# Attention state kept as diagonal 32x32 blocks: the update in four column groups, the product with the queries in four tiles

## The chip, the cores and the metric

One core of a Trainium2 chip runs the kernel. The metric is the device time of one execution in microseconds (us), the median over several runs. TensorE (PE in the profile) multiplies matrices, and the loading of its stationary operand is shown as an engine of its own, PEld. DVE is VectorE, ACT is ScalarE, POOL is GpSimd, SP issues most of the DMA.

## The reference, cut to what matters

A block of two layers over x of shape 2 x 2048 x 256: chunked linear attention with 16 heads of 16 channels, then a mixture of 32 experts with 6 picked for each row, and a shared expert. All of it is float32. What the change touches is the attention:

```
kv = jnp.einsum('bhncd,bhnce->bhnde', kc, vc)          # 16x16 for each head and chunk
kv = jnp.cumsum(kv, axis=2)                             # the state, summed over earlier chunks
inter = jnp.einsum('bhncd,bhnde->bhnce', qc, kv)        # queries times state
s = jnp.einsum('bhncd,bhnmd->bhncm', qc, kc)            # scores within a chunk, masked
intra = jnp.einsum('bhncm,bhnmd->bhncd', s, vc)
o = (inter + intra)
```

## The kernel before, in words

The program has two parts, one after the other. `phase_a` does the layer norms, the attention, the router and the sending of rows to their experts' regions in memory (`dispatch`, on POOL). `phase_b` first computes part of the shared expert while POOL sends the last rows, and then runs a loop over 224 tiles of 128 rows through the experts.

`phase_a` walks over 8 spans of 256 tokens of each of the two batch entries. The first and the last span are written out, the six between them are run by a loop with two spans in its body. A span has four units u = 0..3, one for each batch entry b = u % 2 and each half t = u // 2 (128 tokens). The kernel computes with chunks of 128 tokens instead of 64, which gives the same sum. Each engine runs its own list of work in a fixed written order and waits on semaphores. In a span TensorE's order is: scores of unit 0, some values and the logits' transposition, scores of unit 1, then `outputs(0)`, `add_state(0)`, `scores(2)`, `outputs(1)`, `add_state(1)`, `scores(3)`, `outputs(2)`, `add_state(2)`, `mean_squares(0)`, the transposition of the next input, `outputs(3)`, `add_state(3)`, and then the projections of the next span with the rest of this one in between (`spread_rms` is the part that waits for the head norm).

- `scores` (L932) multiplies keys and queries of eight pairs of heads, four at a time in tiles of 32 rows, into the four banks of `pg`. There is one copy of `pg`, so the scores of a unit wait until DVE has masked those of the unit before (`mask_scores`, L737, two instructions into `sT`, semaphore `s_masked`).
- `outputs` gives for each half f of the heads one product of the masked state `kvm` with the queries `qT` (L947, 128 rows by 128 columns, mostly zeros outside the 16x16 blocks of the heads), and adds eight products of `vz` and `sT` onto it (L952, four column groups of 32, twice), in the bank `b` of `po`.
- `add_state` adds keys times values to the state in `pkv` (L965): for each f the full 128x128 product of 8 heads' keys with 8 heads' values. Of it only the blocks on the diagonal are wanted.
- `mask_state` on DVE (L746) copies the state out of `pkv`, times `kvmask`, which is the scale on the 16x16 diagonal blocks and zero elsewhere. It reads and writes 2 x 128 columns.

DVE's order in a span is: masks of the scores with `mask_state` behind them, and between these the 19 small steps of the routing of the span before (`add_bias`, `group_scores`, `pick_groups`, `pick_experts`), each waiting for the last; the first span has none. Then come `invert_rms` (L751), on which `spread_rms` (L984) waits, and the rest. ACT squares the finished outputs (L575) when the second unit of a batch entry is done, and `mean_squares` (L974) waits for it.

A float32 product stands in the trace as two records of each kind, PE and PEld, for each matmul of the source.

Of the kernel before, what the change touches and what calls it, by code (L numbers as in the profile page):

```python
# [11 lines left out]
ALU = mybir.AluOpType  # L12
# [3 lines left out]
P = 128  # L16
B, L, D = 2, 2048, 256
T = B * L
H, DK = 16, 16
# [12 lines left out]
SCALE = DK ** -0.5  # L32
# [29 lines left out]
def moe_block_kernel(nc, x, wq, wk, wv, wo, fq1_w, fq1_b, fq2_w, fq2_b, fk1_w, fk1_b, fk2_w, fk2_b,  # L62
# [9 lines left out]
    with ExitStack() as ctx:  # L72
# [69 lines left out]
        route = {name: have[name] for name in ROUTE_NAMES}  # L142

        phase_a(nc, ctx, sb, sem, sems, locals())
        phase_b(nc, ctx, sb, sem, sems, locals())


def bc(ap, axis, n):

    ap = ap.unsqueeze(axis)  # L150
    shape = list(ap.shape)
    shape[axis] = n
    return ap.to_broadcast(shape)


def apart(eng, sem, value, passed):


    eng.wait_ge(sem, value)
    eng.sem_inc(passed, 1)  # L160
# [100 lines left out]
def phase_a(nc, ctx, sb, sem, sems, g):  # L261
# [4 lines left out]
    gu_loaded, sh_loaded, router_cols, passed = (  # L266
        g[k] for k in ("gu_loaded", "sh_loaded", "router_cols", "passed"))
# [3 lines left out]
    with ExitStack() as own:  # L271
        def t2(name, shape, dt=F32):
            return [sb(f"{name}{b}", shape, dt, own) for b in range(2)]

        def t1(name, shape, dt=F32):
            return sb(name, shape, dt, own)
# [1 line left out]

        ones128 = t1("ones128", [P, P])
        hblock = t1("hblock", [P, 8, DK])  # L280
        kvmask = t1("kvmask", [P, P])
        hsrc = t1("hsrc", [P, 2, B * HEADROWS])
        hexp = t1("hexp", [B * HEADROWS, 2, P])
        cmask = t1("cmask", [P, P])
        pair_on = t1("pair_on", [P, 2])
# [22 lines left out]
        qT = t2("qT", [P, 2, SPAN])  # L308
        qz = t2("qz", [P, 2, 2, SPAN])
        vz = t2("vz", [P, ST, PAIRS, 3, DK])  # L310
        ktok = t2("ktok", [P, ST, 2, P])
        sT = t2("sT", [P, 2, 4, 2, P])
        kvm = t2("kvm", [P, 2, P])
        sq = t2("sq", [P, 2, SPAN])
        rms = t1("rms", [B * HEADROWS, SPAN])

# [16 lines left out]
        pkv = own.enter_context(nc.psum_tensor("pkv", [P, 2, 2 * P], F32))  # L333
        pr = own.enter_context(nc.psum_tensor("pr", [P, 512], F32))
        po = own.enter_context(nc.psum_tensor("po", [P, 2, 512], F32))
# [22 lines left out]
        s_masked = sem("s_masked")  # L358
        kv_ready, kvm_made, o_ready, oT_made = (sems(n) for n in ("kv_ready", "kvm_made", "o_ready", "oT_made"))
# [19 lines left out]
        UNITS = ST * B  # L379
# [290 lines left out]
        def _(dve):  # L670
            n = 0

            def link(ins):
                nonlocal n
                n += 1
                ins.then_inc(R["route_step"], 1)
                dve.wait_ge(R["route_step"], n)
# [1 line left out]

            dve.wait_ge(consts_made, 1)  # L680
            link(nc.vector.tensor_copy(rep16[:], bc(ident[0:DK, 0:DK], 1, 8)))
            link(nc.vector.tensor_scalar(kvmask[:], hblock[:].rearrange("p h d -> p (h d)"), SCALE, None, ALU.mult))
            for f in range(2):
                link(nc.vector.tensor_copy(
                    hsrc[:, f, :].rearrange("p (b h) -> p b h", b=B)[:, :, 8 * f:8 * f + 8],
                    bc(hblock[:, :, 0], 1, B)))
            link(nc.vector.tensor_reduce(pair_on[:], hblock[:, :, 0].rearrange("p (r a) -> p a r", a=2), AX_X, ALU.add))
            link(nc.vector.tensor_copy(first_row[:], first_i[:]))
            link(nc.vector.tensor_copy(next_row[:], first_i[:]))
            link(nc.vector.tensor_copy(g["part_f"][:], g["part_i"][:]))  # L690
# [51 lines left out]
            def mask_state(i, u):  # L742

                b = u % 2
                dve.wait_ge(kv_ready[b], ST * i + u // 2 + 1)
                nc.vector.tensor_tensor(kvm[b][:], pkv[:, b, 0:2 * P].rearrange("p (f e) -> p f e", f=2),  # L746
                                        bc(kvmask[:], 1, 2), ALU.mult).then_inc(kvm_made[b], 1)

            def invert_rms(i):
                dve.wait_ge(rms_made, i + 1)  # L750
# [32 lines left out]
            def one_span(i, p, first, last):  # L783
# [6 lines left out]
                if not last:  # L790
                    input_scale(i + 1)
                mask_scores(i, 1)
                mask_state(i, 0)
                add_bias()
                mask_scores(i, 2)
                mask_state(i, 1)
                group_scores()
                mask_scores(i, 3)
                mask_state(i, 2)
                pick_groups()  # L800
                pick_experts()
# [38 lines left out]
        def _(pe):  # L840
# [5 lines left out]
            for n, bk in ((2, 2), (3, 3)):  # L846
                for k in range(KD):
                    for r in range(KD):
                        ins = nc.tensor.transpose(pg[:, bk, (k * KD + r) * P:(k * KD + r + 1) * P],
                                                  nat[:, n, r, k * P:(k + 1) * P], ident[:])  # L850
# [3 lines left out]
            for m in range(4):  # L854
                ins = nc.tensor.transpose(pg[:, 1, m * P:(m + 1) * P], gsb[:, m, :], ident[:])
            ins.then_inc(setup_pe, 1)
            pe.wait_ge(setup_dve, 3)
            for m in range(4):
                for k in range(KD):
                    for f in range(2):  # L860
                        ins = nc.tensor.matmul(pg[:, m, (k * 2 + f) * P:(k * 2 + f + 1) * P],
                                               nat[:, m // 2, f, k * P:(k + 1) * P], fmap[:, m, :],
                                               start=True, stop=True)
# [74 lines left out]
            def outputs(i, u, first):  # L938
                b, t = u % 2, u // 2
                if t == 0:  # L940
                    pe.wait_ge(vz_made[b], i + 1)
                if t or not first:
                    pe.wait_ge(kvm_made[b], ST * i + t)
                pe.wait_ge(s_masked, 2 * UNITS * i + 2 * u + 2)
                for f in range(2):
                    cols = slice(f * SPAN + t * P, f * SPAN + (t + 1) * P)
                    nc.tensor.matmul(po[:, b, cols], kvm[b][:, f, :], qT[b][:, f, t * P:(t + 1) * P],  # L947
                                     start=True, stop=False, skip_group_check=True)
                    for a in range(2):
                        for q in range(4):  # L950

                            ins = nc.tensor.matmul(  # L952
                                po[32 * q:32 * q + 32, b, cols],
                                vz[b][:, t, 4 * f + q, a:a + 2, :].rearrange("p a e -> p (a e)"),
                                sT[u % 2][:, f, q, a, :], start=False, stop=(a == 1 and q == 3),
                                skip_group_check=True)
                ins.then_inc(o_ready[b], 1)

            def add_state(i, u, first):
                b, t = u % 2, u // 2  # L960

                if u or not first:
                    pe.wait_ge(kvm_made[1 - b], ST * i + (t + b))
                for f in range(2):
                    ins = nc.tensor.matmul(pkv[:, b, f * P:(f + 1) * P], ktok[b][:, t, f, :],  # L965
                                           vz[b][:, t, 4 * f:4 * f + 4, 0:3:2, :],
                                           start=False, stop=True, skip_group_check=True)
                ins.then_inc(kv_ready[b], 1)

            def mean_squares(i, b):  # L970
# [49 lines left out]
            def one_span(i, p, first, last):  # L1020
                scores(i, 0)
                project_values(i, 1)
                if not first:
                    turn_logits(i - 1)
                scores(i, 1)
                outputs(i, 0, first)
                add_state(i, 0, first)
                scores(i, 2)
                outputs(i, 1, first)
                add_state(i, 1, first)  # L1030
                scores(i, 3)
                outputs(i, 2, first)
                add_state(i, 2, first)
                mean_squares(i, 0)
                pe.wait_ge(s_masked, 2 * UNITS * i + 2 * UNITS)
# [712 lines left out]
```

## Time and profile before

| | us |
|---|---|
| median of 3 runs | 1147.65 (1146.11 to 1149.48) |
| the profiled execution, its own time | 1147.26 |
| its span | 1145.2 |
| TensorE busy in the span | 1061.7 |
| VectorE busy in the span | 574.0 |
| first to last `add_state` (L965) | 52.5 to 375.1 |

The span is what the profiler records; the execution's own time is 2.06 us more. Both are of one execution, and the median of the three runs is 0.39 us above that execution's time. Busy time overlaps between engines, and a matmul's busy time holds a part that the next one overlaps.

### The profile page before, as it was taken

How to read it: one execution, taken by the hardware profiler on the slowest of the kernel's cores; microseconds unless marked ns; L12 is line 12 of the kernel's file. 1: busy time of each engine (PE TensorE's matmuls, PEld its weight loads, DVE VectorE, ACT ScalarE, POOL GpSimd, SP SyncE). 2: the span in 40 equal slices, each digit the busy share in tenths (PEclk: the TensorE clock that was granted, in tenths of full speed). 3: DMA queues.
4: the chain of work that ended last, by engine and by line, in shares of the span. 5: the costliest groups of instructions: out<-in, count | busy, mean ns of one | idle time of the engine just before them, and what ended most of it. 6: DMA issues, size and time to landing. Idle time of an engine off the chain costs nothing.

```text
span 1145.2 us, 23758 instructions
## 1 busy us (share of the span) xinstructions
PE 1061.7 (93%) x6256; PEld 778.2 (68%) x6257; DVE 574.0 (50%) x1750; ACT 375.8 (33%) x1015; POOL 542.8 (47%) x449
## 2 busy tenths in 40 slices
PE   3999999999999647979999999999999999999998
PEld 3776776777777314547777777777777777777755
DVE  3447676676566524324444444444444444444445
ACT  1444535535444200113333333333333333333310
POOL 2000536437347175204655656566565656665620
PEclk9999999999999777999999999999999999999999
DMA  5213547447347277325666666666666666666678
GB/s 182 89 56 107 167 120 220 132 130 222 123 132 234 74 223 215 120 69 88 102 101 102 103 100 107 102 101 101 101 102 102 101 104 101 104 102 101 93 194 287
DMA packets 140182, 146.41 MB, mean 128 GB/s; under 512 B 13462, under 2 KB 131958, under 8 KB 140150
## 3 DMA queue, kind: packets, MB, share of 16 engines
q0 software_dynamic: 41472, 54.65, 28.8%
q1 hardware_dynamic: 92096, 84.49, 26.3%
q10 hardware_dynamic: 6582, 6.85, 2.3%
q8 instruction: 19, 0.31, 0.1%
q14 instruction: 13, 0.11, 0.0%
HBM read 69.93 MB, written 76.01 MB: 127 GB/s over the span
## 4 chain that ended last, share of the span: by engine, by line
PE 54%; issue 1%; ACT 0%; DVE 0%
PE pb L1631 23%; PE pb L1641 18%; PE pb L1619 4%; PE pb L1651 4%; PE pb L1670 3%; PE pb L1685 2%; ACT xeT L1498 0%; DVE wgu L1591 0%; ACT sg L1511 0%
## 5 line engine op out<-in xcount | busy, mean ns | idle before, releaser
L1484 POOL DMA_INDIRECT acc_d<-ye,token x224 | 349.2, 1559 | 282.2 <-DMA acc_d<-ye,token 119.1
L1631 PE MATMUL pb<-wgu,xeT 128*128 x896 | 304.8, 461 | 2.2 <-ACT xeT L1498 2.2
L253 POOL DMA_INDIRECT rows_d<-xp,slots x192 | 186.3, 970 | 246.8 <-issue 167.4
L1641 PE MATMUL pb<-wd,hT 88*128 x896 | 234.5, 384 | 9.4 <-issue 9.4
L1631 PEld LDWEIGHTS pb<-wgu,xeT 128*128 128x128 f32 x896 | 170.6, 191 | 63.4 <-issue 3.6
L1511 ACT ACTIVATE sg<-pb 128x177 f32<-128x177 f32 x224 | 71.5, 319 | 383.8 <-PE pb L1631 383.8
L1641 PEld LDWEIGHTS pb<-wd,hT 88*128 88x128 f32 x896 | 152.1, 190 | 30.1 <-issue 16.6
L1548 DVE COPY token<-xp 128x1 uint32<-128x1 uint32 x224 | 34.4, 154 | 263.3 <-ACT sg L1511 255.3
L897 PE MATMUL pg<-xnT,wqk 128*128 128x256 f32 x512 | 118.1, 382 | 0.3 <-ACT xnT L536 0.3
L1537 DVE COPY ye<-pb 128x256 f32<-128x256 f32 x224 | 95.0, 424 | 42.8 <-PE pb L1641 25.1
L897 PEld LDWEIGHTS pg<-xnT,wqk 128*128 128x128 f32 x512 | 94.9, 190 | 17.4 <-issue 5.2
L1619 PEld LDWEIGHTS pb<-ident,xp 128*128 128x128 f32 x448 | 62.5, 140 | 62.3 <-issue 38.1
L1552 DVE SCALAR_TENSOR_TENSOR h<-hg,sg,pb 128x176 f32<-128x176 f32 x224 | 89.1, 398 | 8.0
L737 DVE TENSOR_TENSOR sT<-pg,cmask 128x1024 f32<-128x1024 f32 x64 | 75.4, 1219 | 30.5 <-PE pg L932 27.8
L1498 ACT ACTIVATE xeT<-pb 128x256 f32<-128x256 f32 x224 | 85.8, 383 | 9.9 <-PE pb L1619 9.8
L1619 PE MATMUL pb<-ident,xp 128*128 128x128 f32 x448 | 85.5, 273 | 2.4 <-PEq L1357 2.4
L1651 PE MATMUL pb<-ident,h 128*88 128x128 f32 x448 | 85.5, 273 | 0.0
L1504 ACT ACTIVATE hT<-pb 88x256 f32<-88x256 f32 x224 | 83.2, 371 | 4.1 <-PE pb L1651 4.1
L1549 DVE TENSOR_TENSOR hg<-pb,sg 128x176 f32<-128x176 f32 x224 | 74.0, 330 | 0.0
L1330 PE MATMUL pb<-shd,hs 128*128 128x256 f32 (+1 forms) x120 | 29.6, 407 | 25.6 <-DVE hs L1273 25.6
L1651 PEld LDWEIGHTS pb<-ident,h 128*88 128x88 f32 x448 | 51.8, 122 | 0.8 <-issue 0.7
L552 ACT ACTIVATE a<-pg,rep 128x256 f32<-128x256 f32 x64 | 30.1, 470 | 60.0 <-PE pg L897 59.6
(201 smaller groups left out, 1054.2 us busy)
## 6 DMA issues: line engine op xcount, KB each, us to landing
xp<-rows_d SPq DMA_DIRECT2D x224, 128.5 KB, 2.4
wgu<-acc_d SPq DMA_DIRECT2D x16, 512.0 KB, 8.1
wgu<-in_L_ffn_gate_w SPq DMA_DIRECT2D x16, 352.0 KB
wgu<-in_L_ffn_up_w SPq DMA_DIRECT2D x16, 352.0 KB
wd<-in_L_ffn_down_w ACTq DMA_DIRECT2D x2, 2816.0 KB
rows_d<-pad_row SPq DMA_DIRECT2D x8, 514.0 KB, 11.5
xt<-in_L_attn_x SPq DMA_DIRECT2D x16, 256.0 KB, 3.1
xr<-in_L_attn_x SPq DMA_DIRECT2D x16, 256.0 KB, 3.9
```

The costliest lines, as they stand in the source:

```text
L253: pool.indirect_dma_start(R["rows_d"][:, :], bass.IndirectOffsetOnAxis(ap=R["slots"][:, b * ST + t, k:k + 1], axis=0), R["xp"][p][b][:, t, ...
L737: nc.vector.tensor_tensor(sT[u % 2][:, f, :, :, :], pg[:, :, f * SPAN:(f + 1) * SPAN].rearrange("p r (a m) -> p r a m", m=P), bc(bc(cmask[ ...
L897: ins = nc.tensor.matmul(pg[:, bank(b, o), m * SPAN:(m + 1) * SPAN], wqk[:, 2 * (r // 2) + m, k, (r % 2) * P:(r % 2 + 1) * P], xnT[b][:, k ...
L1484: pool.indirect_dma_start(acc_d[s % 2][:, :], bass.IndirectOffsetOnAxis(ap=token[s][:], axis=0), ye[z][:], None, compute_op=ALU.add).then_ ...
L1498: nc.scalar.activation(xeT[p][:].rearrange("p k t -> p (k t)"), pb[:, p, 0:2 * P], ACT.Copy)\
L1504: nc.scalar.activation(hT[p][:].rearrange("p k t -> p (k t)"), pb[0:MH, 4 + p, 0:2 * P], ACT.Copy)\
L1537: nc.vector.tensor_copy(ye[z][:], pb[:, 6 + s % 2, 0:D]).then_inc(ye_made[s % 2], 1)
L1552: nc.vector.scalar_tensor_tensor(out=h[p][:], in0=hg[p][:], scalar=sg[p][:, M:M + 1], in1=pb[:, 2 + p, M + 1:WIDE], op0=ALU.mult, op1=ALU. ...
L1619: ins = nc.tensor.transpose(pb[:, p, k * P:(k + 1) * P], xe[z][:, k * P:(k + 1) * P], ident[:])
L1631: ins = nc.tensor.matmul(pb[:, 2 + p, 0:WIDE], xeT[p][:, k, :], wgu[:, bass.ds(e, 1), k, :].rearrange("p o c -> p (o c)"), start=(k == 0), ...
L1641: ins = nc.tensor.matmul(pb[:, 6 + p, 0:D], hT[p][:, k, :], wd[0:MH, bass.ds(e, 1), k, :].rearrange("p o d -> p (o d)"), start=(k == 0), s ...
L1651: ins = nc.tensor.transpose(pb[0:MH, 4 + p, k * P:(k + 1) * P], h[p][:, k * MH:(k + 1) * MH], ident[:])
```

## The change

The state is kept as four 32x32 blocks for each half f, one for each pair of heads, at the partitions of that pair: `pkv[rows, b, 32 f : 32 f + 32]`. `add_state` gives for each f four matmuls, of 32 columns of keys and the 32 value columns of the same pair, each into its own column group. `outputs` takes the state's part as four matmuls for each f, each with 32 rows and 32 columns, at the same rows of `kvm`, `qT` and `po`. `mask_state` and its mask shrink from 2 x 128 to 2 x 32 columns. The wait for `s_masked` in `outputs` is followed by an increment of a semaphore that nobody waits for (`apart`).

```
-        kvmask = t1("kvmask", [P, P])
+        kvmask = t1("kvmask", [P, 2, DK])
...
-        kvm = t2("kvm", [P, 2, P])
+        kvm = t2("kvm", [P, 2, 2 * DK])
...
-            link(nc.vector.tensor_scalar(kvmask[:], hblock[:].rearrange("p h d -> p (h d)"), SCALE, None, ALU.mult))
...
+            link(nc.vector.tensor_scalar(kvmask[:], bc(pair_on[:], 2, DK), SCALE, None, ALU.mult))
...
-                nc.vector.tensor_tensor(kvm[b][:], pkv[:, b, 0:2 * P].rearrange("p (f e) -> p f e", f=2),
-                                        bc(kvmask[:], 1, 2), ALU.mult).then_inc(kvm_made[b], 1)
+                nc.vector.tensor_tensor(kvm[b][:], pkv[:, b, 0:4 * DK].rearrange("p (f e) -> p f e", f=2),
+                                        bc(kvmask[:].rearrange("p a d -> p (a d)"), 1, 2), ALU.mult)\
+                  .then_inc(kvm_made[b], 1)
...
-                pe.wait_ge(s_masked, 2 * UNITS * i + 2 * u + 2)
+                apart(pe, s_masked, 2 * UNITS * i + 2 * u + 2, passed)
                 for f in range(2):
                     cols = slice(f * SPAN + t * P, f * SPAN + (t + 1) * P)
-                    nc.tensor.matmul(po[:, b, cols], kvm[b][:, f, :], qT[b][:, f, t * P:(t + 1) * P],
-                                     start=True, stop=False, skip_group_check=True)
+                    for q in range(4):
+                        rows = slice(32 * q, 32 * q + 32)
+                        nc.tensor.matmul(po[rows, b, cols], kvm[b][rows, f, :], qT[b][rows, f, t * P:(t + 1) * P],
+                                         start=True, stop=False, skip_group_check=True)
...
-                    ins = nc.tensor.matmul(pkv[:, b, f * P:(f + 1) * P], ktok[b][:, t, f, :],
-                                           vz[b][:, t, 4 * f:4 * f + 4, 0:3:2, :],
-                                           start=False, stop=True, skip_group_check=True)
+                    for q in range(4):
+                        rows = slice(32 * q, 32 * q + 32)
+                        ins = nc.tensor.matmul(pkv[rows, b, 2 * DK * f:2 * DK * (f + 1)], ktok[b][:, t, f, rows],
+                                               vz[b][:, t, 4 * f + q, 0:3:2, :],
+                                               start=False, stop=True, skip_group_check=True)
```

TensorE, in the body of the loop, unit 2 of a span, before. The shape is that of the output, partitions by columns:

```order
L932 MATMUL pg<-qz,kT 128x256 x7
L947 MATMUL po<-qT,kvm 128x128 [waits s_masked,kvm_made0]
L952 MATMUL po<-sT,vz 32x128 x8
L947 MATMUL po<-qT,kvm 128x128
L952 MATMUL po<-sT,vz 32x128 x8
L965 MATMUL pkv<-vz,ktok 128x128 [waits kvm_made1]
L965 MATMUL pkv<-vz,ktok 128x128
L974 MATMUL pr<-sq,hsrc 32x256 [waits score_made,sq_made]
```

The same place with the change:

```order
L933 MATMUL pg<-qz,kT 128x256 x7
L950 MATMUL po<-qT,kvm 32x128 [waits kvm_made0,s_masked]
L950 MATMUL po<-qT,kvm 32x128 x3
L955 MATMUL po<-sT,vz 32x128 x8
L950 MATMUL po<-qT,kvm 32x128 x4
L955 MATMUL po<-sT,vz 32x128 x8
L970 MATMUL pkv<-vz,ktok 32x32 [waits kvm_made1]
L970 MATMUL pkv<-vz,ktok 32x32 x7
L979 MATMUL pr<-sq,hsrc 32x256 [waits score_made,sq_made]
```

The order of the work and its waits stay; each of the two L947 has become four, and the two L965 have become eight, so that a unit has 40 matmuls with its scores where it had 28.

VectorE, the masks of a span, as a piece of the difference:

```order
 L737 TENSOR_TENSOR sT<-pg,cmask 128x1024 x2
-L746 TENSOR_TENSOR kvm<-pkv,kvmask 128x256
-L737 TENSOR_TENSOR sT<-pg,cmask 128x1024 x2
-L746 TENSOR_TENSOR kvm<-pkv,kvmask 128x256
-L737 TENSOR_TENSOR sT<-pg,cmask 128x1024 x2
```

Nothing moves there either: the same instructions follow with 128x64 in place of 128x256.

## Rows read from the trace of the kernel before

**Rows 1.** The page's part 1: busy time of each engine.

```profile
PE 1061.7 (93%) x6256; PEld 778.2 (68%) x6257; DVE 574.0 (50%) x1750; ACT 375.8 (33%) x1015; POOL 542.8 (47%) x449
```

**Rows 2.** 200 to 240 us: busy us of PE, PEld, DVE, ACT, POOL; clock, DMA, GB/s.

```profile
200.00:240.00 40.00, 38.72 (x344) 29.68 (x344) 26.81 (x73) 18.73 (x37) 22.05 (x23) 1.00 0.55 161
```

**Rows 3.** Waits of PE from 60 to 376 us: total, times, longest.

```profile
PE pg L932 <- DVE sT L737: 5.4, 14, 0.5
...
PE pr L974 <- ACT sq L575: 0.9, 6, 0.2
```

**Rows 4.** Timeline of PE in one span of the loop: start, us.

```profile
226.53 1.15 PE L932 MATMUL pg<-qz,kT 32*128 32x256 f32 x16 [0.44 <-DVE sT L737]
227.60 0.49 PE L947 MATMUL po<-qT,kvm 128*128 128x128 f32 x2
228.02 0.64 PE L952 MATMUL po<-sT,vz 128*32 128x128 f32 x16
228.60 0.49 PE L947 MATMUL po<-qT,kvm 128*128 128x128 f32 x2
...
229.59 0.71 PE L965 MATMUL pkv<-vz,ktok 128*128 128x128 f32 x4
230.23 1.15 PE L932 MATMUL pg<-qz,kT 32*128 32x256 f32 x16
...
234.26 1.15 PE L932 MATMUL pg<-qz,kT 32*128 32x256 f32 x16 [0.26 <-DVE sT L737]
...
238.19 1.05 PE L974 MATMUL pr<-sq,hsrc 128*32 128x256 f32 x4 [0.16 <-ACT sq L575]
...
241.99 0.71 PE L965 MATMUL pkv<-vz,ktok 128*128 128x128 f32 x4
242.53 1.89 PE L897 MATMUL pg<-xnT,wqk 128*128 128x256 f32 x8
```

**Rows 5.** Timeline of DVE in the same span.

```profile
227.74 2.36 DVE L737 TENSOR_TENSOR sT<-pg,cmask 128x1024 f32<-128x1024 f32 x2 [0.99 <-PE pg L932]
230.34 0.42 DVE L746 TENSOR_TENSOR kvm<-pkv,kvmask 128x256 f32<-128x256 f32 x1 [0.24 <-PE pkv L965]
...
231.85 2.35 DVE L737 TENSOR_TENSOR sT<-pg,cmask 128x1024 f32<-128x1024 f32 x2
...
236.14 2.35 DVE L737 TENSOR_TENSOR sT<-pg,cmask 128x1024 f32<-128x1024 f32 x2 [0.15 <-DVE gsc L186]
```

**Rows 6.** PE's L952: two narrow windows of the timeline, then its durations in ns (min/median/max).

```profile
228.02 0.32 PE L952 MATMUL po<-sT,vz 128*32 128x128 f32 x4
```

```profile
228.16 0.51 PE L952 MATMUL po<-sT,vz 128*32 128x128 f32 x12
```

```profile
L952 PE MATMUL po<-sT,vz x16: 272/273/297, 228.0 to 228.4; 128*32 128x128 f32 x16
```

**Rows 7.** Timeline of PE in the routing: the last products of L241.

```profile
207.72 0.25 PE L241 MATMUL pr<-chosen,onesb 128*128 128x32 bf16 x4
```

**Rows 8.** Groups of DVE by form, 60 to 380 us: busy, mean ns.

```profile
L746 DVE TENSOR_TENSOR kvm<-pkv,kvmask 128x256 f32<-128x256 f32 x30 | 12.5, 417 | 6.1 <-PE pkv L965 6.1
...
L214 DVE TENSOR_TENSOR slot<-pr,next_row 128x128 f32<-128x128 f32 x6 | 1.7, 280 | 0.0
```

**Rows 9.** Timeline of PE in the first span.

```profile
53.12 1.15 PE L932 MATMUL pg<-qz,kT 32*128 32x256 f32 x16
...
56.84 0.71 PE L932 MATMUL pg<-qz,kT 32*128 32x256 f32 x8
```

**Rows 10.** Timeline of the last span, DVE and then PE.

```profile
377.75 1.73 DVE L751 RECIPROCAL rms<-rms 64x256 f32<-64x256 f32 x1
```

```profile
379.54 2.08 PE L984 MATMUL po<-rms,hexp 32*128 32x256 f32 x8 [3.00 <-DVE rms L751]
```

**Rows 11.** Waits from 366 to 520 us, where the second part begins.

```profile
PE pb L1330 <- DVE hs L1273: 25.6, 2, 23.4
...
POOL jj_i L1208 <- POOLq L271: 23.4, 1, 23.4
```

## The prediction, made before the changed kernel ran

> **What bounds the kernel now.** I read the busy shares first, then a stretch of the attention, then the waits of TensorE there, then the order in time of one span. TensorE is busy for 93% of the span [rows 1], and in a stretch of 40 us within the attention for 38.72 us at a full clock, where VectorE has 26.81 [rows 2]. So TensorE sets the pace, but not alone. Its waits between 60 and 376 us are few: 5.4 us before the scores for the masked scores of VectorE, and 0.9 us before the mean squares for ScalarE [rows 3]. They tell where a shorter TensorE would run into another engine, so the unit must be read from start to start.
>
> In the span of [rows 4, 5] the scores of units 1, 2 and 3 start at 226.53, 230.23 and 234.26, pitches of 3.70 and 4.03 us, and the mean squares at 238.19, 3.93 us later. The first pitch is TensorE's own work. The second ends in a wait of 0.26 for the masks. The third ends in a wait of 0.16 for ScalarE, which itself starts when the outputs of unit 2 end. The other loop spans show the same order of waits.
>
> There is a loop beside TensorE's. The scores start at 226.53, the mask at 227.74 (1.21 us later), it takes 2.36, and the next scores can start 0.06 us behind a mask's end (231.85 + 2.35 = 234.20, scores at 234.26). That makes 3.63 us, which no saving on TensorE shortens, since there is one copy of the score banks. The first pitch stands only 0.07 above it.
>
> **The product with the queries.** L947 starts at 227.60 and the next kind of work at 228.02: 0.42 us for two records. I take the cost of four tiles from L952, which also runs four tiles of 128 columns. Its first four records begin at 228.02, the next four from 228.16 on, about 0.135 later [rows 6]. One record lasts 0.273 [rows 6], all sixteen 0.64 [rows 4], so the last begins 0.37 after the first, and the next shape begins at 0.58: 0.21 from a last start to the next shape. With four tiles the product is two groups of four: 0 and 0.135, the last start near 0.155, and 0.21 behind it, 0.36 us. It saves 0.06 each, 0.12 a unit. Bounds: 0.33 if a group loads faster; and if the four tiles take turns, eight streams of 0.11 (L952's later groups are (0.37 - 0.02 - 0.135)/2 = 0.11 apart) and 0.10 of the change of shape (the 0.21 without the last stream's 0.11), 0.98 us. No row shows four row tiles that write one bank. I take 0.36, since both kinds of four tiles that the trace has (L932 by rows, L952 by columns) run side by side.
>
> The Trainium skill (TensorEngine Tiling (Array Packing), section Gotcha 1: PSUM Pressure) says that different row tiles cannot access the same PSUM bank at the same time. Here the four tiles are different row tiles, and all write bank b of `po`, in different partitions. By that rule the product would take the 0.98 us; it is the rival below.
>
> **The state update.** L965 runs from 229.59 to 230.23, 0.64 us, and the 0.21 before it is the end of L952 before the shape changes: 0.85 from L952's last start to the scores [rows 4, 6]. The new update has L952's shape, 128 rows by 32 columns, so no change of shape stands between them. Its sixteen records are four groups. The first comes 0.11 behind L952's last group; then three pitches, each for 32 streamed columns instead of 128. I bound a pitch by 0.11 (no gain from fewer columns) and by 0.03 (a quarter of it). The nearest row with 32 columns is L241: four records of about 0.178 us in 0.25, so 0.024 from one to the next [rows 7], though on the full array. I take 0.04. Behind the last start, 0.02 for the four, and 0.13 for the short stream and the end. Sum: 0.11 + 0.12 + 0.15 = 0.38, so 0.47 less. The bounds are 0.50 and 0.26 less. In unit 3 the projection follows, which has L965's shape: L965 there takes 242.53 - 241.99 = 0.54, and with the 0.21 before it 0.75. After the change the 0.38 is followed by a change of shape, whose first load of 128 columns lies open: in L947's 0.42 two streams of 0.11 and 0.10 for the change of shape leave 0.10 for it. That makes 0.48, so 0.27 less (bounds 0.06 and 0.30).
>
> **VectorE's copy.** 128x256 takes 0.417, and 128x128 out of PSUM 0.280 [rows 8]: 1.07 ns a column, so 64 columns take about 0.21. It saves 0.20. Bounds: nothing, and 0.25.
>
> So TensorE's list gets shorter by 0.12 + 0.47 = 0.59 in each unit, 19 us over the 32. Most of it is lost in waits, and this is the sum that counts:
>
> - First pitch, 3.70 to 3.63: 0.07.
> - Second pitch. The copy of the state started at 230.34, after 0.24 of waiting for TensorE, where the mask had ended at 230.10; the next mask began 1.51 later, at 231.85 [rows 5]. Now the update ends early enough, so the copy starts at 230.10, and is 0.20 shorter: mask at 231.41. The scores that it needs start 0.07 early at 230.16, and 1.21 later is 231.37, so the mask is set by VectorE's steps. It comes 0.44 early, and so do the scores of unit 3 (the first 0.07 is within this).
> - Up to the mean squares: ScalarE's square waits for the outputs alone, so 0.12 from the two products, and the update's gain is lost in the wait.
> - Unit 3: products 0.12 and update 0.27. Behind them TensorE is busy without a wait up to the next span, so this is gained whole. The mask of unit 3, at 236.14, comes 0.44 + 0.20 early, and is no hindrance.
>
> A loop span gains 0.44 + 0.12 + 0.12 + 0.27 = 0.95, six of them 5.7 us. The first span has no routing, and its scores are at 53.12 and 56.84 [rows 9]; both pitches fall to 3.63, which gives 0.07 + 0.09 + 0.12 + 0.12 + 0.27 = 0.67. In the last span the end is VectorE's: the routing's steps, the last copy, the reciprocal at 377.75, and TensorE waits 3.00 us for it [rows 10]. That chain gains 0.44, and 0.20 for each of the three copies that stand on it: 1.04. Sum: 7.4 us.
>
> **What lies behind the attention** keeps its length. POOL waits 23.4 us for the end of the first part and then sends rows; VectorE waits for them, and TensorE 23.4 us for VectorE [rows 11]. That chain starts at the end of the attention, so it moves forward whole. The profiled execution would take 1147.26 - 7.4 = 1139.9 and the median, 0.39 above, 1140.3. The added `sem_inc` in `outputs` costs nothing that I can find: the wait was there, and the scores stream over it. If it cost 0.05 in each of the 32 units, it would be 1.6 us at most.
>
> **Rivals.**
> (a) The bank. If the four tiles of the product take turns, each costs 0.56 more than L947. A unit on TensorE becomes 3.70 + 1.12 - 0.47 = 4.35. The first pitch loses 0.65, the second 0.32 against 4.03, the stretch to the mean squares 1.12, and unit 3 1.12 - 0.27 = 0.85. That is 2.94 a span, 23.5 over eight: 1171. It decides from about 0.6 us for the product on: up to 0.26 more than 0.36 hides behind the masks in two pitches, but the four products of units 2 and 3 are open, and 4 x 0.24 eats the 0.95. For it speaks that no row has this combination; against it, that both simpler ones run side by side, and that L952 writes four quadrants of one bank at once.
> (b) Only VectorE's part works. The tiles give nothing and the update's groups keep the pitch of 0.11 (update 0.26 less, in unit 3 0.06). A loop span then gains 0.44 up to unit 3's scores and 0.06 behind them: 0.50 x 6, with 0.22 in the first span and 1.04 in the last 4.3 us: 1143.4.
> (c) The gain is given back. If masks, ScalarE and the dispatch set the end of each span by waits that I read as slack, the 0.95 goes into a longer wait before the next span: 1147.65. Against it: after the mean squares of unit 3 TensorE has no wait over 0.5 us in a span [rows 3].
> (d) TensorE does more in other ways: 48 more matmuls a span, 96 more records; at 0.024 each without any overlap [rows 7] 2.3 us a span, 18.4 in all, against the 7.4 gained: 1158.7. Against it, four of L952's records start within 0.05 us of each other [rows 6].
>
> **Chances.** The forecast 0.73, (a) 0.06, (b) 0.10, (c) 0.07, (d) 0.04. A measurement of this kernel can tell about 0.3%, 3.4 us, from no change. The forecast counts as faster but for 0.02 where it falls short; (b) at 4.3 us splits into 0.07 faster and 0.03 same; (c) is same; (a) and (d) are slower. Faster 0.78, same 0.12, slower 0.10. The range is from 1137.0 (the larger saving of every term, 8.9 us, less 1.7 for the spread of the three runs) to 1145.0, which takes in (b) with the same spread.
>
> **What would show it.** L970 starts with no gap behind L955 and without a new open load, and L970's first start to the scores is near 0.25 us. L950's first start to L955 is 0.36; over 0.6 would be (a). The copy is a row of 128x64 near 0.21. The scores of a loop span have pitches of 3.63 and 4.03 - 0.37 = 3.66, and the wait L932 for DVE grows from 5.4 us to over 8. From span to span it is 0.95 us less. Wrong would be a longer L950, a mask that waits for something new, or a transition to the second part that does not move forward with the attention's end.

## The result: slower by 0.5%, with TensorE busy for less time

| | before | after |
|---|---|---|
| median, us | 1146.11 (7 runs, 1144.34 to 1149.48) | 1151.69 (7 runs, 1150.43 to 1155.85) |
| span of the profiled execution | 1145.2 | 1149.2 |
| TensorE busy | 1061.7 | 1049.5 |
| last `spread_rms` starts | 379.54 | 385.13 |

The ratio is 1.0049, interval 1.0029 to 1.0069. The forecast was 1140.3 and 1137.0 to 1145.0; this lies outside it and on the other side. TensorE is busy 12 us less and the program takes longer, so it must stand still somewhere. One loop span of the changed kernel, TensorE's timeline, answers [rows 4]:

```profile
92.19 1.15 PE L933 MATMUL pg<-qz,kT 32*128 32x256 f32 x16 [0.45 <-DVE sT L737]
93.27 0.42 PE L950 MATMUL po<-qT,kvm 32*32 32x128 f32 x8
93.62 0.64 PE L955 MATMUL po<-sT,vz 128*32 128x128 f32 x16
...
95.00 0.31 PE L970 MATMUL pkv<-vz,ktok 128*32 128x32 f32 x16
95.82 1.15 PE L933 MATMUL pg<-qz,kT 32*128 32x256 f32 x16 [0.51 <-DVE sT L737]
...
99.46 1.15 PE L933 MATMUL pg<-qz,kT 32*128 32x256 f32 x16 [0.53 <-DVE sT L737]
...
103.26 1.05 PE L979 MATMUL pr<-sq,hsrc 128*32 128x256 f32 x4 [0.67 <-ACT sq L575]
```

Here the units are as they were meant to be: the product takes 0.35 (93.27 to 93.62), the pitches are 3.63, 3.64 and 3.80, and waits of 0.5 to 0.7 stand before each. The copy, of VectorE's groups by form, answers [rows 8]:

```profile
L746 DVE TENSOR_TENSOR kvm<-pkv,kvmask 128x64 f32<-128x64 f32 x29 | 6.3, 216 | 4.3 <-PE pkv L970 4.2
```

The waits of TensorE in the attention (44 to 386 us; total, times, longest) show what is new beside [rows 3]:

```profile
PE pg L933 <- DVE sT L737: 11.6, 22, 0.7
PE pg L933 <- issue: 8.6, 2, 4.3
```

The first row is the forecast's. The second was in no row before: twice the scores start 4.3 us late, with no engine that they wait for. TensorE's timeline shows where:

```profile
176.05 0.64 PE L1016 MATMUL pr<-sq,wr 128*32 128x128 f32 x16 [0.42 <-issue]
181.02 2.09 PE L933 MATMUL pg<-qz,kT 32*128 32x256 f32 x16 [4.33 <-issue]
183.04 3.64 PE L917 MATMUL po<-wvT,xnT 128*128 128x256 f32 x8
```

L1016 ends a span and L933 begins the next; between these two the loop jumps back. The jump's own row (durations in ns: min/median/max) is, before and after:

```profile
L1073 PEldq COMPARE_BRANCH  x3: 76/220/226, 177.9 to 355.9; - x3
```

```profile
L1078 PEldq COMPARE_BRANCH  x3: 83/4529/4539, 176.2 to 362.9; - x3
```

Of three, the last isn't taken and costs 76 and 83 ns. The two taken cost 226 ns at most before and 4.5 us now. The queue that carries instructions (packets, MB, share), first before, then after:

```profile
q8 instruction: 19, 0.31, 0.1%
```

```profile
q8 instruction: 40, 0.66, 0.2%
```

These packets are of 16,384 bytes. Before, none ran between 163 and 363 us: the second and third pass of the loop used what the first had brought. After, they run in every pass. Counted between two jumps, a pass has 1616 TensorE instructions before and 2004 after, since each of the 96 matmuls added in two spans is four instructions (two loads, two products); the other four come with the increments in `outputs` (in the experiments below, the product with them adds 196 for 48 matmuls, the update without them 192).

Start of the scores of unit 0, from span to span, in us:

| kernel | 1-2 | 2-3 | 3-4 (jump) | 4-5 | 5-6 (jump) | 6-7 | 7-8 |
|---|---|---|---|---|---|---|---|
| before | 43.67 | 44.49 | 44.57 | 44.48 | 44.49 | 44.48 | 44.41 |
| after | 43.27 | 43.55 | 48.90 | 45.63 | 47.95 | 45.08 | 43.60 |

Against 43.55 the four middle numbers are 5.35, 2.08, 4.40 and 1.53 too long, 13.4 us. Of this 4.33 each are the two stalls. Another 1.0 stands in the span 3-4 ahead of its jump, where TensorE waits once for 0.60 us in the midst of L955 with no engine that it waits for. The 2.08 and 1.53 are the spans behind the jumps, in which TensorE restarts at half clock. In the changed kernel's stretches the granted clock falls behind the stall to 0.50, which is 1.2 GHz, and the scores above last 2.09 instead of 1.15:

```profile
175.00:180.00 5.00, 1.27 (x19) 0.60 (x18) 0.66 (x4) 1.89 (x5) 3.87 (x4) 0.96 0.73 203
180.00:185.00 5.00, 3.98 (x21) 2.84 (x22) 1.82 (x2) 0.00 (x0) 3.85 (x4) 0.50 1.04 337
```

The balance closes: 7.8 gained (below; 0.4 of it is an earlier start that no tile explains), 13.4 lost, 5.6 late at the last `spread_rms`.

### The profile page after: what moved, and what is told of

It is laid out like the page before. It is cut to its first block, busy times and chain, and to the rows that moved or that the text cites. A ratio compares the mean times of both kernels' runs of the same rounds, so it can differ in the third digit from the quotient of the medians.

```text
span 1149.2 us, 25309 instructions
## 1 busy us (share of the span) xinstructions
PE 1049.5 (91%) x7024; PEld 764.9 (67%) x7025; DVE 566.5 (49%) x1750; ACT 376.0 (33%) x1015; POOL 542.5 (47%) x449
## 4 chain that ended last, share of the span: by engine, by line
PE 54%; issue 1%; ACT 0%; DVE 0%
PE pb L1636 23%; PE pb L1646 18%; PE pb L1624 4%; PE pb L1656 4%; PE pb L1675 3%; PE pb L1690 1%; ACT xeT L1503 0%; DVE wgu L1596 0%
## 5 line engine op out<-in xcount | busy, mean ns | idle before, releaser
L933 PE MATMUL pg<-qz,kT 32*128 32x256 f32 x512 | 38.5, 416 | 20.2 <-DVE sT L737 11.6
```

## The experiments

Theory 1: the loop body no longer stays on the chip, and each jump back waits for its target to be fetched. The rival: something in the tiles costs by itself.

**Written out.** TensorE's six middle spans without a loop, with the whole change, and the same for the kernel before:

```
-            with pe.Fori(1, NSPAN - 1, 2) as i:
+            for i in range(1, NSPAN - 1, 2):
```

> The whole change, with TensorE's list for the six middle spans written out instead of looped; the other engines keep their loops. Theory 1 (fetch): the loop body grew from 1616 to 2004 TensorE instructions, no longer stays on the chip, and TensorE stands still for the fetch at each jump back, some 13 us in all with the half clock that follows. Written out there is no jump: every span-to-span pitch near 43.5 us, no stall of some us before the scores, about 8 us below the kernel before (near 1138 where before is 1146). Rival (the tiles themselves cost, by bank or shape): the time stays near the changed kernel, 5 us above before.

> The kernel before with TensorE's middle spans written out. Theory 1: its loop of 1616 instructions had no stall to lose (its three passes agree within 0.1 us), so the time stays within 2 us of the kernel before, and what the first experiment gains beyond it is the tiles' worth. Rival (jumps cost in any loop): some us faster than before.

The changed kernel written out took 1140.87 against 1147.06, ratio 0.9943 (0.9927 to 0.9960); the kernel before written out 1147.51, 1.0005 (0.9991 to 1.0018). The time falls by 6.2 us where about 8 were expected, and both pitches are longer than in a loop, 43.78 and 44.66. TensorE's row at the same place has no stall, though as many packets of instructions are fetched (38):

```profile
175.51 0.65 PE L1016 MATMUL pr<-sq,wr 128*32 128x128 f32 x16 [0.42 <-issue]
176.09 1.15 PE L933 MATMUL pg<-qz,kT 32*128 32x256 f32 x16
```

So the fetch alone is cheap (one stall of 0.56 us in six spans), and the jump to what is gone is dear. The rival falls: the tiles are 0.88 us a span faster than their written-out counterpart.

**The length without the tiles.** Six increments behind each projection matmul, in the loop and written out:

```
+                        for _ in range(6):
+                            pe.sem_inc(passed, 1)
```

> The kernel before, its loop kept, with six semaphore increments that nobody waits for behind each projection matmul: 192 more instructions a span, 384 in the loop body, as many as the change adds, and no tile. Theory 1: instruction blocks are fetched in every pass and TensorE stalls by some us before the scores behind each jump back: 8 to 15 us above the kernel before. Rival (the tiles cost, not the length): within 2 us of the kernel before.

> The same padding with TensorE's middle spans written out: the control for what the increments cost by themselves. Theory 1: within 3 us of the kernel before, well below the padded loop. Rival (the increments slow TensorE's sequencer): as slow as the padded loop.

Measured: 1247.92 looped and 1226.37 written out, against 1147.06. The increments cost 79 us by themselves, so both absolute numbers miss what I expected. The pair still tells: without a tile, the loop costs 21.6 us against the same work written out, with taken jumps of 4.3 and 4.6 us. Behind each jump TensorE stops a second time, before the last record of the first scores, for 4.0 and 3.6 us. The body has 2000 instructions.

**One part at a time**, looped. `e3` is the product's edit of the diff alone, `e4` the update's with a copy that spreads 32 columns over 128, `e7` the copy alone, `kvm[b][:, :, 0:32]`, which leaves out three quarters of the state.

> The kernel before, looped, with the product with the queries alone in four tiles; update and copy as before. The loop body is 1616 + 192 = 1808 instructions and a few. Theory 1: the product takes 0.36 instead of 0.42, and without stalls a span gains 0.07 + 0.12 + 0.12 and some: near 0.3, 2.5 us in all. Whether 1808 still stays on the chip is open: if it does not, two spans have a stall of some us before the scores, and the time is 5 to 12 us above before. Rival (the length doesn't matter, the product is what costs): the unit's pitches longer than before, in every span.

> The kernel before, looped, with the state update alone in column groups; the product with the queries stays 128 by 128, and the copy spreads the 32 columns over the 128 of the mask in two instructions. The loop body is 1808 instructions, as with the product alone. Theory 1: the same stalls as with the product alone, since they go by length; in the spans without one, the pitch is 0.4 shorter than before (0.27 behind unit 3, the rest before the second mask, less what the second copy costs). Rival (the update's shape costs): pitches longer in every span.

> The kernel before, with the copy of the state cut to 2 x 32 of its 2 x 128 columns and nothing else; the rest of the masked state stays zero, so the product with the queries lacks three quarters of the heads' state. Loop body unchanged at 1616 instructions. Theory 1: no fetch, no stall; the copy takes 0.21 instead of 0.42, the second pitch falls by 0.20, the last span by 0.6: a span-to-span pitch of 44.28 and 1.5 to 2 us in all, too little to be told from no change by the time alone.

| kernel | instructions a pass | pitch without stall | jump, us | ratio |
|---|---|---|---|---|
| product alone | 1812 | 44.27 | 4.5 | 1.0103 (1.0078 to 1.0129) |
| update alone | 1808 | 43.90 | 4.5 | 1.0077 (1.0050 to 1.0103) |
| copy alone | 1616 | 44.29 | 0.2 | 0.9983 (0.9970 to 0.9996) |

Each part makes a span shorter, by 0.22, 0.59 and 0.20 against 44.49. Each of the first two alone is slower in time than both together: the stalls are the same, the two spans behind the jumps lose 5.1 and 4.5 us where both together lose 3.6, and the gain is less. The copy alone adds no instruction and is the one looped version below before.

**Length or place.** Half the product in tiles (`if f == 1` keeps L947), and then the kernel before with its loop untouched and increments in front of it:

```
             one_span(0, 0, True, False)
+            for _ in range(200):      # and 64, 128
+                pe.sem_inc(passed, 1)
             with pe.Fori(1, NSPAN - 1, 2) as i:
```

> The kernel before, looped, with only the first half's product with the queries in four tiles: a loop body of about 1712 instructions, between the 1616 that were fetched once and the 1808 that were fetched in each of three passes. The fetches come in blocks of 16384 bytes, 256 instructions; counted from the first record, the body before lies in 7 such blocks, those of 1808 and more in 8 or 9. Theory 2 (a count of blocks decides): this one lies in 7 too, so no stall, and a pitch near 44.4. Rival (any length over 1616 or so): 4.4 us of stall at both jumps, 13 us in all.

> The kernel before, its loop of 1616 instructions untouched, with 200 semaphore increments that nobody waits for in front of it, some 10 us once. They move the body so that it lies across 8 blocks of 256 instead of 7. Theory 2 (blocks): stalls of 4.4 us at both jumps in a body that has none before, with fetches in each pass. Rival (length alone): three passes as before, pitch 44.5, and only the 10 us in front.

> The kernel before, looped, with 64 increments in front of the loop, some 10 us once. Nothing is changed in the loop. If blocks of 256 instructions decide (7 stay, 8 do not), the 1616 instructions lie in 8 blocks for about three tenths of all starting places; that 0 and 200 do not move them there and 1716 instructions do lie in 8 leaves starts from 0.22 to 0.69 of a block, and then a shift of 64 (a quarter block) or one of 128 (a half) must: the one of 64 if the start is at 0.5 or beyond. A stall of 4.4 us at both jumps then. Rival (length alone, a limit between 1616 and 1716): neither stalls.

> The same with 128 increments, some 20 us once in front of the loop. By blocks it stalls at both jumps if the body's start lies below half a block, else the shift of 64 does. By length alone it doesn't.

The half product (1716 instructions) stalls, 1163.00 against 1146.22, which at first spoke for a limit by length; the shift by 200 doesn't stall (1183.26; the last `spread_rms` starts 32.8 us later than before, 30.4 of it the increments and 2.2 a span behind them that starts at half clock), which spoke against the block count as I had placed it. The two smaller shifts settle it, since by blocks one of them must stall, and by length alone neither does. 64 has jumps of 0.2 us, 128 has these, with the body as it was:

```profile
L1075 PEldq COMPARE_BRANCH  x3: 83/4557/4559, 199.8 to 400.5; - x3
```

Single executions took 1165.24 and 1188.84 against 1146.04, 9.5 and 19.3 us of it the increments, and with the shift of 128 38 packets came instead of 19. A packet holds some 256 instructions: written out, the change adds 1551 to TensorE's list, and 6 packets (38 for 32), which is 259 for each, an estimate. In blocks of 256 instructions, 1616 are 6.31: they lie across 7 blocks where the body starts below 0.69 of a block, else across 8. With a start between 0.22 and 0.44 (which no trace shows directly), 0, +0.25 and +0.78 give 7 and +0.50 gives 8; the half product starts 48 instructions later and is 6.7 blocks long, so it gives 8. All bodies of 1808 and more lie across 8 or 9. So seven blocks stay and eight don't: this one rule, with one start fitted to the runs, agrees with all ten looped kernels of this study, and a limit by length alone does not. My two first expectations here both failed because I had counted the start from the trace's first record.

The Trainium skill (Runtime: NRT & Kernel Launch, section Instruction fetch mechanics) says that TensorE holds 2048 instructions, filled in blocks of 256, and that a taken branch to a target outside the window waits for a fetch. The block's size (packets of 16,384 bytes) and the wait (4.3 to 4.6 us) agree with the traces. The same section speaks of a window of two such pages; here seven stayed, so the measurement decides.

**The fastest.** In the written-out list the scores started 0.15 us behind a mask's end instead of 0.06. Swapped:

```
-                pe.wait_ge(qz_made[b], 2 * i + 2)
                 if u == 0:
                     pe.wait_ge(q_made[1], 4 * i + 4)
                 else:
                     pe.wait_ge(s_masked, 2 * UNITS * i + 2 * u)
+                pe.wait_ge(qz_made[b], 2 * i + 2)
```

> The whole change, written out, with the two waits of the scores in the other order, the wait for the queries behind the wait for the masks. Written out, the scores start 0.15 us behind a mask's end, in the loop 0.06, because the wait for the masks stood in an instruction of its own ahead of the one that waited for the queries. Theory: with the order turned the matmul itself waits for the masks, three pitches a span lose 0.09 each, the span-to-span pitch falls from 43.78 to about 43.5, and the time is 1.5 to 2 us below the first written-out kernel, 8 below before. Rival (the 0.15 is of the written-out list, whatever the order): no change against it.

> The kernel before, written out, with the scores' two waits in the other order, as in the fastest version: the control for what is the tiles' and what the waits'. The second and third pitch of a span end in a wait for the masks, so they lose 0.09 each or a little less: span to span 44.66 falls to 44.5, against 43.55 with the tiles.

The whole change, written out and swapped, took 1140.68 against 1148.35, 0.9938 (0.9921 to 0.9955), with a pitch of 43.55. The control without tiles has 44.48, and 1148.26 against 1146.22, 1.0009 (0.9987 to 1.0031). So 0.93 us a span is the tiles', and about 0.2 the order of the waits, which the pitch shows and the intervals do not: they overlap between the two tiled versions. The control is no faster than the looped kernel before (44.48 against 44.49). The change without its jumps is thus worth 7.7 us by the medians and 5.2 to 9.1 by the interval, where the forecast had 7.4. In the two profiled executions the last `spread_rms` starts at 372.50 with the tiles and at 378.73 without, 6.2 us earlier; one wait for instructions in the tiled one makes a span 0.85 longer (44.40).

## Why the prediction was wrong

- **The product**, 0.36: measured 0.35. The bank of rival (a) is no matter: eight records start within 0.42 - 0.28 = 0.14 us of each other, so four tiles with rows of their own write one bank side by side, in different partitions. The Trainium skill (TensorEngine Tiling (Array Packing), section Gotcha 1: PSUM Pressure) says that different row tiles cannot access the same PSUM bank at the same time; by that the product would have taken 0.98, so the measurement decides.
- **The update**: L970's sixteen records of 0.196 last 0.31, so they start within 0.115: three pitches of about 0.03, my lower bound, where I took 0.04. In units 0 to 2 its surplus is lost in the wait, as forecast.
- **The copy**, 0.21: measured 0.216.
- **Unit 3** was forecast to gain 0.12 + 0.27 = 0.39 and gained 0.26 in every span. Its rows before, then after:

```profile
240.10 0.39 PE L947 MATMUL po<-qT,kvm 128*128 128x128 f32 x2
240.42 0.64 PE L952 MATMUL po<-sT,vz 128*32 128x128 f32 x16
...
244.36 0.83 PE L974 MATMUL pr<-sq,hsrc 128*32 128x256 f32 x3
```

```profile
105.26 0.42 PE L950 MATMUL po<-qT,kvm 32*32 32x128 f32 x8
105.61 0.64 PE L955 MATMUL po<-sT,vz 128*32 128x128 f32 x16
...
107.00 0.31 PE L970 MATMUL pkv<-vz,ktok 128*32 128x32 f32 x16
107.23 1.99 PE L898 MATMUL pg<-xnT,wqk 128*128 128x256 f32 x8
109.16 1.05 PE L979 MATMUL pr<-sq,hsrc 128*32 128x256 f32 x4
```

Before, its first product stood behind a transposition of its own shape, and took 0.32 and not the 0.42 of the other units; in four tiles it takes 0.35, and starts 1.02 behind the transposition's start where it was 0.93. With the product alone unit 3 is 0.06 longer (4.40 for 4.34 from the mean squares to the projection), where the forecast had 0.12 less. The update gains 0.32 there, with the update alone (0.42 up to the projection, and 0.10 given back in it), where the forecast had 0.27.
- **The pitches** of a loop span: 3.63, 3.66 and 3.81 forecast, 3.63, 3.64 and 3.80 measured; the span 0.94 shorter, forecast 0.95. That this is so close is partly luck: unit 3 lacks 0.13, and the second pitch gives more than was forecast, since it was 4.10 before in four of the six loop spans, and not the 4.03 of the span that I had read. The first span gained 0.40 and not 0.67. Half of that is unit 3 again; the rest is that its written-out scores start 0.15 behind a mask and not 0.06, so its pitches stayed at 3.71 and 3.70. The last gained 1.41 from its first scores to `spread_rms` (23.25 to 21.84), and not 1.04. With the first scores 0.40 early (45.30 for 45.70, a start that varies from 45.3 to 47.3 among the unpadded kernels of this study) that is 0.40 + 0.40 + 6 x 0.94 + 1.41 = 7.85. Without the start, which no tile explains, it is 7.45, where the forecast had 7.4; the first span's 0.27 too little and the last's 0.37 too much nearly cancel.
- **What lies behind** kept its length: from the last `spread_rms` to the end 765.6 before, 764.1 after, within the spread of the study's other traces (762.6 to 771.3).
- **The step that failed** is the cost of more matmuls. Rival (d) asked it and priced each new record by the time that it takes to issue, 0.024 us, which it does not even cost. The sum had no term for where instructions come from, and so put at nothing what cost 13.4 us. Its price is not by instruction but by jump: nothing up to seven blocks, then 4.3 us and a restart at 1.2 GHz for each jump that is taken. The trace of before held the clue, and I did not read it: the instruction queue's 19 packets, and a branch of 220 ns.
- Rival (c), "given back", was the nearest in absolute time (1147.65) and had the wrong mechanism; nothing was given back by a wait for another engine. As a difference from before, the measured 5.6 later lies as far from its 0 as from the 11.0 of (d), whose mechanism was wrong as well.

## What to carry to other kernels

Before splitting matmuls into tiles inside a hardware loop, count the instructions between two jumps (a float32 matmul is four) and look whether the instruction queue is silent in the later passes. If it is, the loop lives on what it holds, and a longer body, or the same body at another place, can cost some us at every jump. Where it doesn't fit, write the list out: here that left one wait for instructions, some 0.8 us, in place of 13.4, though the written-out spans were 0.2 us longer until two waits were swapped. A price for a new shape depends on what stands ahead of it: read it at each place, as in unit 3, and not at one for all.

## What the hardware showed that I had not expected

- A taken jump whose target was still there: 0.22 us. One whose target was gone: 4.3 to 4.6 us in six kernels.
- A loop can be pushed over the edge by code in front of it: 128 instructions (half a block) did it, 64 and 200 did not.
- The restart can stall again: with the shift of 128 the spans behind the jumps took 50.69 and 52.34 us instead of 44.5, with a further gap in the weight loads of 4.0 and 4.6 us soon after the jump.
- An increment of a semaphore on TensorE's list is not free in a row: 200 of them took 30.4 us, 0.15 each. The single one in `outputs` cost nothing that can be seen (scores to product 1.07 before, 1.08 after).
- Written-out code has its own fetch stalls, small ones: once 0.56 us within the six spans of the first written-out version, which made that span 0.82 longer (44.60 for 43.78).
